# A recurrence with attention and expert layers on one core: another table of places for the same operations

### What does this kernel compute?

```python
# x: (4, 256, 128); all float32
def step(h, xs):                                  # 256 steps, one after another
    z = sigmoid(xz + h @ U_z + vz); r = sigmoid(xr + h @ U_r + vr)
    hh = tanh(xh + r * h @ U + vh)
    return (1 - z) * h + z * hh
x1 = x + causal_mean(scan(step, x))
x2 = (silu(x1 @ w1) * (x1 @ w3) @ w2 + top2_of_8(gelu(x1 @ W1e) @ W2e)) / 3
x3 = x2 + causal_attention(rms(x2)) @ wo          # 16 heads of 8, softmax
out = x1 + x3 + top2_of_4(rms(x3))                # experts with gelu and silu
...
```

### What does the change do?

Only the tables differ: WHEN (the places of all side pieces), FILL_AFTER and FILL_LATE, and EXTRA. The operations, their banks and their waits are the same. In the table before, pieces of mixture (gelus) stand among the last tile's exponentials; in the new one they stand behind them.

```diff
     "act.exps": (
...
-        (521, 522, 523, 524, 528, 529, 531, 532, 533, 536, 540, 541, 542, 545, 547, 548,),
-        (573, 574, 575, 576, 580, 581, 584, 585, 586, 589, 592, 593, 594, 597, 602, 603,),
-        (617, 619, 620, 622, 628, 633, 634, 635, 638, 639, 642, 643, 644, 645, 650, 651,),
+        (499, 501, 502, 503, 504, 505, 506, 509, 511, 512, 513, 516, 518, 519, 521, 522,),
+        (552, 554, 555, 556, 558, 559, 562, 563, 566, 567, 569, 570, 575, 576, 579, 580,),
+        (596, 598, 599, 600, 601, 602, 603, 604, 609, 610, 613, 614, 617, 618, 619, 620,),
     ),
     "act.mixture": (
...
-        (513, 514, 516, 517, 518, 519, 520,),
-        (566, 567, 568, 569, 570, 571, 572,),
-        (618, 621, 623, 626, 627, 631, 632,),
-        (657, 658, 659, 660, 661, 662, 663,),
+        (479, 481, 483, 485, 487, 488, 490,),
+        (545, 546, 547, 548, 549, 550, 551,),
+        (597, 621, 622, 623, 626, 627, 628,),
+        (636, 637, 638, 639, 640, 641, 642,),
     ),
...
     "pe.mixture": (
...
-        (516, 517, 518, 519, 523, 524, 525, 526, 527, 532, 533, 534, 535, 536, 537, 538, 539, 544, 545, 546,),
-        (628, 629, 630, 631, 632, 633, 634, 635, 636, 637, 638, 639, 640, 641, 642, 643, 644, 645, 646, 647,),
-        (719, 720, 721, 724, 725, 726, 727, 728, 729, 730, 735, 736, 743, 744, 745, 746, 747, 748, 749, 750,),
-        (801, 802, 803, 804, 805, 806, 807, 808, 809, 810, 811, 812, 813, 814, 815, 816, 817, 818, 819, 820,),
+        (479.01, 481, 482, 482.01, 483, 483.01, 484, 484.01, 485, 485.01, 486, 487, 488, 488.01, 489, 490, 491, 492,
+         493, 494,),
+        (575, 578, 579, 580, 581, 582, 583, 584, 585, 586, 587, 588, 589, 590, 591, 592, 593, 594, 595, 596,),
+        (668, 669, 670, 675, 676, 677, 678, 679, 684, 685, 716, 717, 718, 719, 721, 722, 723, 724, 725, 726,),
+        (750, 751, 752, 753, 754, 755, 756, 757, 758, 759, 760, 761, 762, 763, 764, 765, 766, 767, 768, 769,),
     ),
     "pe.part1": (
...
-        (494, 496.01, 497, 509, 509.01, 510.01, 511, 512, 513, 514, 515, 520, 521, 522, 528, 529, 530, 531, 540, 541,
-         542, 543, 551, 558, 566, 573,),
+        (454.01, 455, 455.01, 460, 460.01, 461, 461.01, 463, 463.01, 464, 464.01, 473, 473.01, 474, 479, 479.02, 480,
+         480.01, 501, 501.01, 502, 502.01, 525, 529, 530, 531,),
...
     "pe.scores": (
...
-        (547, 548, 549, 550, 552, 553, 556, 557, 564, 565, 571, 572, 579, 580, 587, 588,),
+        (497, 498, 499, 500, 503, 504, 505, 506, 507, 508, 511, 512, 517, 518, 523, 524,),
...
-FILL_LATE = 240
+FILL_LATE = 219
...
-EXTRA = {153: 1984, 197: 1184, 229: 1504, 271: 2048, 309: 1984, 339: 1760, 387: 1824, 417: 1760, 469: 2112, 507: 2176,}
+EXTRA = {149: 1984, 183: 1760, 217: 2016, 261: 1760, 291: 2080, 329: 1760, 361: 2144, 399: 608, 427: 1568, 459: 2048,
+         501: 2016,}
```

More of the change, by code:

```diff
@@ L31 @@
     "act.exps": (
[8 rows of a table removed]
[8 rows of a table added]
     ),
     "act.mixture": (
[L42 to L45, removed]
-        (513, 514, 516, 517, 518, 519, 520,),
-        (566, 567, 568, 569, 570, 571, 572,),
-        (618, 621, 623, 626, 627, 631, 632,),
-        (657, 658, 659, 660, 661, 662, 663,),
+        (178, 181, 183, 184, 186, 187, 189,),
+        (254, 259, 261, 262, 264, 265, 267,),
@@ L50 @@
+        (324, 327, 329, 330, 332, 333, 335,),
+        (406, 408, 411, 412, 414, 415, 417,),
+        (479, 481, 483, 485, 487, 488, 490,),
+        (545, 546, 547, 548, 549, 550, 551,),
+        (597, 621, 622, 623, 626, 627, 628,),
+        (636, 637, 638, 639, 640, 641, 642,),
     ),
     "act.part1": (
[L52 to L59, removed]
+        (69, 69.01, 73, 76, 82, 102, 105,),
+        (132, 133, 137, 140, 146, 174, 177,),
+        (198, 199, 203, 206, 214, 237, 240,),
+        (274, 275, 279, 282, 288, 312, 315,),
+        (342, 343, 347, 350, 358, 386, 389,),
+        (395, 397, 401, 404, 423, 449.01, 452,),
+        (455, 457, 461, 464, 474, 520, 523,),
@@ L60 @@
+        (528, 529, 532, 534, 535, 553, 557,),
     ),
     "act.qkv": (
[8 rows of a table removed]
[8 rows of a table added]
     ),
     "act.spreads": (
[8 rows of a table removed]
[8 rows of a table added]
     ),
     "dve.attention": (
[9 rows of a table removed]
[8 rows of a table added]
     ),
     "dve.gate": (
[8 rows of a table removed]
[8 rows of a table added]
     ),
     "dve.mixture": (
[L103 to L109, removed]
@@ L110 @@
-        (696, 698, 699, 703, 704, 705, 706,),
+        (185, 186, 187, 190, 194, 195, 196,),
+        (263, 264, 265, 268, 270, 271, 272,),
+        (331, 332, 333, 336, 338, 339, 340,),
+        (413, 414, 415, 417.01, 419, 420, 421,),
+        (485, 486, 487, 490.01, 492, 493, 494,),
+        (565, 566, 567, 575, 576, 577, 578,),
+        (629, 630, 631, 632, 633, 634, 635,),
+        (653, 655, 656, 662, 663, 664, 665,),
     ),
     "dve.part1": (
[8 rows of a table removed]
[8 rows of a table added]
     ),
     "dve.prefix": (
-        (64, 65, 66, 66.01,),
@@ L124 @@
[L124 to L130, removed]
+        (63, 64, 65, 65.01,),
+        (127, 128, 129, 129.01,),
+        (191, 192, 193, 193.01,),
+        (255, 256, 267, 267.01,),
+        (322, 323, 324, 324.01,),
+        (383, 384, 385, 385.01,),
+        (447, 448, 449, 449.01,),
+        (512, 514, 516,),
@@ L131 @@
     ),
     "dve.qkv": (
[L133 to L140, removed]
+        (107, 108, 116, 117, 118,),
+        (189, 190.01, 197, 198, 199,),
+        (241, 242, 249, 250, 252,),
+        (317, 320.01, 335, 337, 341,),
+        (391, 393.01, 399, 400, 403.01,),
@@ L141 @@
+        (453, 454, 462, 463, 464,),
+        (520, 521, 543, 544, 546,),
+        (590, 591, 594, 595, 596,),
     ),
     "dve.router": (
[8 rows of a table removed]
[8 rows of a table added]
     ),
     "dve.setup": (
-        (0, 1, 2, 3, 4, 19, 20, 21, 22, 23, 24, 25,),
+        (0, 1, 2, 2.01, 3, 19, 20, 21, 22, 23, 24, 25,),
     ),
     "pe.mixture": (
[12 rows of a table removed]
[13 rows of a table added]
     ),
     "pe.part1": (
[16 rows of a table removed]
[16 rows of a table added]
     ),
     "pe.qkv": (
-        (125,),
-        (218,),
-        (294,),
-        (339,),
-        (417,),
-        (497.01,),
-        (604,),
-        (713,),
+        (121,),
@@ L196 @@
+        (203,),
+        (254.01,),
+        (344,),
+        (406,),
+        (466.01,),
+        (572,),
+        (652,),
     ),
     "pe.scores": (
[8 rows of a table removed]
[8 rows of a table added]
     ),
@@ L229 @@
         (3, 4, 5, 6,),
-        (10, 11, 12, 13,),
+        (11, 12, 13, 14,),
         (19, 20, 21, 23,),
         (28, 29, 30, 31,),
-        (37, 38, 39, 41,),
-        (46, 47, 48, 49,),
+        (37, 38, 39, 40,),
+        (46, 47, 48, 51,),
         (55, 56, 59, 60,),
-        (64, 65, 66, 68,),
+        (64, 65, 66, 67,),
     ),
     "pool.mixture": (
-        (14, 17,),
-        (24, 26,),
-        (34, 35,),
+        (10, 15,),
+        (24, 25,),
+        (32, 34,),
         (43, 44,),
@@ L250 @@
         (8, 9,),
-        (16, 18,),
-        (25, 27,),
-        (33, 36,),
+        (17, 18,),
+        (26, 27,),
+        (35, 36,),
         (42, 45,),
-        (51, 54,),
-        (58, 63,),
+        (49, 54,),
+        (57, 63,),
     ),
@@ L259 @@
         (7,),
-        (15,),
+        (16,),
         (22,),
-        (32,),
-        (40,),
+        (33,),
+        (41,),
         (50,),
-        (57,),
-        (67,),
-    ),
-}
-FILL_AFTER = (0, 0, 0, 0, 928, 0, 0, 0, 0, 0, 0, 0, 0, 0, 0, 0, 0, 0, 0, 0, 0, 0, 0, 0, 0, 0, 0, 0, 0, 0, 0, 0, 0, 0,
[9 rows of a table removed]
-FILL_LATE = 240
+        (58,),
+        (68,),
+    ),
+}
+FILL_AFTER = (0, 0, 0, 0, 0, 0, 0, 0, 0, 0, 0, 0, 0, 0, 0, 0, 0, 0, 0, 0, 0, 0, 0, 0, 0, 0, 0, 0, 0, 0, 0, 0, 0, 0, 0,
[7 rows of a table added]
+FILL_LATE = 219
 PLACE, TURN_PLACE = 1024, 1024
-EXTRA = {153: 1984, 197: 1184, 229: 1504, 271: 2048, 309: 1984, 339: 1760, 387: 1824, 417: 1760, 469: 2112, 507: 2176,}
+EXTRA = {149: 1984, 183: 1760, 217: 2016, 261: 1760, 291: 2080, 329: 1760, 361: 2144, 399: 608, 427: 1568, 459: 2048,
+         501: 2016,}
 REC = [("W_z", P), ("W_r", P), ("W", P), ("U_z", P), ("U_r", P), ("U", P), ("C_z", P), ("C_r", P), ("C", P)]
```

### What did one profiled run look like?

One profiled execution on the slowest core, in us unless ns is written; L12 is line 12 of the kernel. 1 busy time (PEld: TensorE's weight loads), 2 busy tenths in 40 slices (PEclk: granted clock), 3 DMA queues, 4 the chain that ended last, 5 costly groups with the idle time before them and its releaser, 6 DMA issues.

```text
span 608.3 us, 13528 instructions
## 1 busy us (share of the span) xinstructions
PE 595.8 (98%) x4972; PEld 525.2 (86%) x4972; DVE 310.2 (51%) x1773; ACT 273.5 (45%) x1189; POOL 93.0 (15%) x81
## 2 busy tenths in 40 slices
PE   9999999999999999999999999999999999999797
PEld 6777888888889989899998989989899888886786
DVE  3443455445546654566455655556645564643424
ACT  1333333334435444344545435544365547354942
POOL 5000100410042004100310000500004015104001
DMA  8000000000000000000000000000000000000000
GB/s 324 2 2 1 2 1 2 1 2 1 2 3 1 6 2 1 1 2 6 1 1 2 1 6 1 2 1 2 6 2 1 2 5 1 2 5 1 1 5 6
DMA packets 2371, 6.31 MB, mean 10 GB/s; under 512 B 384, under 2 KB 1792, under 8 KB 2048
## 3 DMA queue, kind: packets, MB, share of 16 engines
q1 hardware_dynamic: 2304, 5.45, 2.4%
HBM read 4.92 MB, written 0.52 MB: 9 GB/s over the span
## 4 chain that ended last, share of the span: by engine, by line
PE 94%; ACT 3%; DVE 2%; issue 1%; POOL 0%; DVEq 0%
PE b L475 32%; PE bk_r L475 27%; PE bk_h L475 21%; PE bk_z L475 10%; PE b L479 4%; ACT L848 1%; ACT p_e L848 1%; ACT L876 0%; ACT ge L801 0%; ACT p_t L861 0%; DVE ao_m L1148 0%; ACT gf L876 0%; DVE acc L1033 0%; DVE nmax L1128 0%; ACT L881 0%
## 5 line engine op out<-in xcount | busy, mean ns | idle before, releaser
L475 PE MATMUL bk_h<-idle 128*128 128x384 bf16 (+6 forms) x633 | 124.2, 307 | 1.1 <-DVE idle L1246 1.1
L775 ACT ACTIVATE tr<-bk_r 128x4 f32<-128x4 f32 x256 | 44.4, 173 | 152.3 <-PE bk_r L475 152.2
L916 DVE SCALAR_TENSOR_TENSOR g_in<-tr,hist 128x4 f32<-128x4 f32 x256 | 42.4, 165 | 108.7 <-ACT tr L775 107.6
L475 PE MATMUL bk_z<-hist,u_half 128*128 128x4 f32 x512 | 93.3, 253 | 0.0
L780 ACT ACTIVATE th<-bk_h 128x4 f32<-128x4 f32 x256 | 44.5, 174 | 108.3 <-PE bk_h L475 107.8
L475 PE MATMUL bk_r<-kept,u_half 128*128 128x4 f32 x510 | 92.4, 252 | 0.0
L475 PEld LDWEIGHTS bk_h<-g_in,u_half 128*128 128x128 f32 x512 | 77.4, 190 | 16.1 <-DVE g_in L916 0.2
L475 PEld LDWEIGHTS bk_r<-new,u_half 128*128 128x128 f32 x510 | 77.1, 190 | 15.9
L475 PE MATMUL bk_r<-idle 128*128 128x384 bf16 (+6 forms) x453 | 88.2, 295 | 0.0
L923 DVE SCALAR_TENSOR_TENSOR new<-tz,th 128x4 f32<-128x4 f32 x256 | 41.7, 163 | 91.0 <-ACT th L780 89.3
L475 PE MATMUL bk_r<-new,u_half 128*128 128x4 f32 x510 | 82.2, 232 | 0.0
(11 more groups left out here) (210 smaller groups left out, 883.1 us busy)
## 6 DMA issues: line engine op xcount, KB each, us to landing
ffn_sb<-ffn SPq DMA_DIRECT2D x1, 1986.0 KB, 11.6
mix_sb<-mix SPq DMA_DIRECT2D x1, 1416.0 KB, 7.3
rec_sb<-rec SPq DMA_DIRECT2D x1, 576.0 KB, 3.4
out<-fin SPq DMA_DIRECT2D x8, 64.0 KB, 1.5
x_sb<-xT SPq DMA_DIRECT2D x1, 448.0 KB, 4.4
cst_sb<-cst SPq DMA_DIRECT2D x1, 234.0 KB, 3.8
cst_sb<-cst SPq DMA_DIRECT2D x1, 64.0 KB, 3.3
x_sb<-xT SPq DMA_DIRECT2D x1, 64.0 KB, 3.4
```

The costliest lines, as they stand in the source:

```text
L475: return pe.matmul(o, w, r, start=start, stop=stop, skip_group_check=True)
L775: act.activation(tr[:, t % 2, :], at(bk_r, t), ACT.Tanh, scale=0.5).then_inc(R["r_act"], 1)
L916: dve.scalar_tensor_tensor(g_in[:, t % 2, :], tr[:, t % 2, :], 1.0, h_of(t - 1), ALU.add, ALU.mult).then_inc(R["g_ready"], 1)
```

### How long did it take before?

| what | before |
|---|---|
| median of 3 runs | 610.33 us |
| profiled execution, its time | 610.09 us |
| its span | 608.3 us |
| PE busy | 595.8 us (98%) |
| DVE busy | 310.2 us (51%) |
| ACT busy | 273.5 us (45%) |
| last update of the recurrence starts | 484.3 us |
| granted TensorE clock | 1.00 of full |

### What was predicted before the run?

The prediction took TensorE's padded stream to bound the recurrence, and every piece behind the last step to cost its own time: 610.3 - 17 (tail) - 4 (exponentials) + 3.6 (recurrence) = 592.9, so 593 us, range 587 to 600.

### Faster or slower?

The edit saved 3.1% of the run time.

The new table takes 592.31 us (median of 4 executions: 588.65, 588.84, 595.77 and 626.23) against 610.28 for the kernel before; the ratio is 0.9685, with a 95% interval of 0.9602 to 0.9767.

A forecast was written before the change was run, and what follows sets the result against it.

The forecast's parts named there:

- 17 us for the head: Behind the last step: carrying some 45 TensorE side pieces ahead of it takes 17 us off the tail.
- TensorE's padded stream paces the recurrence: In the recurrence: every place is padded with filler to 1,024 columns, so added TensorE work mostly replaces filler.
- The cost of the denser places: In the recurrence: EXTRA's 0.6 us, 2 us for more side work and perhaps 1 us of collisions; 3.6 us lost.
- what loaded steps cost over bare ones: In the recurrence: steps with side work cost about 26 us more than 256 bare steps.
- Its 8%: In the recurrence: 8% more side work is carried, costing 2 us more.
- the 1 us for collisions: In the recurrence: collisions from the added side work cost perhaps 1 us.
- The uninterrupted exponentials: Last tile: with gelus behind all exponentials, six table loads of 1.28 us in the chain are not needed; 4 us won.
- what comes back: Last tile: part of the 7.7 us of loads returns, as the mixture then trails the exponentials; 4 us remain won.
- 13,280 columns less of filler: In the tail: filler shrinks from 40,672 to 27,392 columns, 5.6 us, largely the table loads.
- The way to end slower: In the recurrence: denser places delay each step's tanh and vector operations by 0.08 us, 20.5 us, about 614 us; slower 0.03.

### Why was the prediction right, and where its sizes were off?

The forecast was 593 us (587 to 600), from a sum of 610.3 - 17 - 4 + 3.6; measured were 592.31 us as a median and 588.65 us at full clock. The range and the direction held, but the nearness of 593 to the median is partly chance: at full clock the sum fell 4.3 us short of the gain, and a lower granted clock in two of four executions, which the forecast did not have, lifted the median back.

**The main cause: work carried across the end of the recurrence.** In the new table 51 of TensorE's side pieces (the forecast said some 45) stand ahead of the last step instead of behind it. From the last hist update to the last tile's first copy the time fell from 27.6 to 7.4 us, while the recurrence grew by 3.4 us. With only this carrying undone (and the 2,016 extra columns of filler that went with it) and everything else new, the fastest execution took 604.27 us instead of 586.79, that is 17.5 of the 21.6 us of gain. In its profile the head of the tail took 31.1 us, of which some 3 go with a fall of the clock that the old table doesn't have (this execution took 607.10 us), and the recurrence took 472.3 us, as with the old table (472.1). The forecast's 17 us for the head was a mis-sized term: it measured 20.2 us, as more than half of the scores were carried (11 pieces and not 8) along with the transposes, exponentials and spreads between them.

**Why it was nearly free inside.** The forecast said that TensorE's padded stream paces the recurrence, so that work there replaces filler. The second half holds: filler busy inside the recurrence fell from 184.5 to 167.5 us. The first half holds for loaded steps only. Padding each place to 1,088 columns instead of 1,024 stretched the recurrence by 16.5 us at a clock of 1.00, but steps without side work stayed at 1.69 us, so there the filler stood in slack of at least 64 columns a place.

The cost of the denser places, put at 3.6 us with EXTRA, measured 3.4, and this nearness is partly luck. The forecast took what loaded steps cost over bare ones as 26 us; its own 1.71 us a step gives 34 us (472.1 - 256 x 1.71), and with the 1.69 us of bare steps it is 39. Its 8% of that would be 2.7 to 3.2 us and not 2, and the 1 us for collisions had no row behind it.

**The uninterrupted exponentials.** The forecast named six table loads of 1.28 us in the chain, said that none of them is needed with the gelus behind, and counted 4 us won. One of the six stays, at 558.80 us and in the chain; the sixth load less is one of the last stretch. The new order for the last tile alone won 2.8 us (605.59 against 608.38, fastest to fastest), and the new table without that order took 2.6 us more than with it. The mis-sized term is what comes back: 4.9 of the 7.7 us, not 3.7. The stretch between the last two normalised tiles has 37.4 us before and 35.0 after, but TensorE's own work in it, busy time less filler, is 27.5 us (32.78 - 5.31) in one and 27.4 us (31.25 - 3.90) in the other, and most of it had run beside the loads: during the old table's six loads, 7.7 us, TensorE was busy 6.6 us, none of it filler. ScalarE's free time did not turn into free time of the chain. How much of the 2.8 us is due to the 3,584 columns of filler that the new order leaves out is not shown.

The Trainium skill, ScalarE: Activation LUTs, section "What ACT_TABLE_LOAD costs", puts a load at about 1,283 ns and a switch at 2.66 us with a drain. The trace agrees on the load and shows no drain: a load that starts at 558.80 us is followed by its gelu at 560.09, so the measurement decides for 1.28 us a switch here.

**The middle of the tail.** 1.9 us came off between the last tile's first copy and the normalised seventh tile (48.0 to 46.1 us). The forecast had no term for it. By the terms, head 3.2 more, middle 1.9 more, last tile 1.2 less, recurrence 0.2 less cost: 4.1 of the missing 4.3 us.

**The filler.** The forecast read 13,280 columns less of filler (5.6 us) as a sign of the loads. As the main cause it is ruled out: the old table without any filler behind the last step was slower (ratio 1.0060, 1.0034 to 1.0086), and the stretch where the new table wins 20.2 us got only 0.6 us shorter. Behind it the same run has falls of the clock, so a gain of a microsecond or two from less filler there is not excluded.

**The way to end slower** was put on denser places delaying the tanh and vector operations, up to 614 us. That did not come; the recurrence grew by 3.4 us. What can push the new kernel past 610 us is the clock: four executions of 588.65, 588.84, 586.79 and 589.16 us stand beside six of 595.77 to 626.23, while 22 of the kernel before on the same chip stayed within 608.38 to 613.16. The carried work is not needed for it. With the carrying undone three of eight executions took 622.26 to 646.40 us, at clocks of 0.970 and 0.931; with the old last tile one of four took 772.88 (0.748); and the old table without filler behind the last step, its recurrence unchanged, took 688.91 (0.868) in one of nine. None lay so high with the new order for the last tile only (ten executions), nor with places of 1,088 columns (four, within 2.3 us). All kernels that show it have less filler than the old one, in the recurrence or behind it, but so has the one with the new last tile only, which doesn't show it; that this is the reason is suggested and not shown, since no disturbed execution was profiled. Where in the kernel it starts stays open.

### What carries over to other kernels?

Where one engine paces a long dependent stage and fills its slack, look first at what stands behind that stage: the side work moved ahead of its last step came off the end almost whole here (20.2 us won for 3.4 us), and an experiment that moves just those pieces back shows it cleanly. Price removed table loads by what the other engines do meanwhile, not by their sum. Padding that leaves a bare step as long as it was says nothing of a loaded one: look at both. A table that leaves less filler should be timed many times over, not only profiled once, since its fastest execution and its median can lie 14 us apart (586.79 and 601.26 us in six executions).

### What did the runs show of the hardware?

In these traces the granted clock fell after pauses of TensorE, and the filler that bridges them was worth its time. In the old table without filler, TensorE was busy 2.29 and 1.57 us in two windows of 4 us, the clock then stood at 0.50 of full (1.2 of 2.4 GHz) for the next one, and the last stretch took 12.9 us instead of 11.0. With the carried work put back without filler, busy 2.20 of 4 us was followed by 4 us at 0.50, in which TensorE was busy throughout, and then by 4 us at 0.99. The Trainium skill, TensorE: Matmul & The Clock Gate, section "What's actually happening", says "the default state is throttled, and activity releases the throttle"; both traces agree in that the clock stands at 0.50 after the pauses and rises again once TensorE is busy.

Not expected: one table of places for the same operations has times at several levels (586.8 to 589.2, 595.8, 601.3, and 625.1 to 626.2 us) where another has one within 5 us, though the profiled executions of both, which are fast ones, have a clock of 1.00 throughout the recurrence.
